# Queries, keys and values from the pixels by merged matrices, with GpSimd adding the positions

**Profile.** The page is one execution under the profiler, slowest core; times in us unless marked ns, Lnnn a source line. Parts: engine busy times, 40 slices in busy tenths (PEclk is TensorE's granted clock), DMA queues, the critical chain, the costliest instruction groups (busy, mean ns, idle before and its releaser), DMA issues. The chain is left out here.

```text
span 1381.2 us, 33034 instructions
## 1 busy us (share of the span) xinstructions
PE 1295.1 (94%) x8946; PEld 1188.9 (86%) x8947; DVE 1184.9 (86%) x3453; ACT 641.1 (46%) x1275; POOL 806.0 (58%) x811
## 2 busy tenths in 40 slices
PE   7799999999999999999999996889999989999995
PEld 6688888888888888888888886889999989999994
DVE  3589999998999989989999898988888878888885
ACT  2122323213223232132231325768877778888882
POOL 1235666656656667566665664655555546665565
PEclk9899999999999999999999999999999999999998
DMA  8501221211212112112121125889999878778872
GB/s 299 180 32 48 73 71 55 88 47 64 79 47 80 63 60 83 47 72 71 52 87 52 63 78 193 282 292 324 334 322 320 297 242 253 249 236 245 246 242 97
DMA packets 84857, 209.34 MB, mean 152 GB/s; under 512 B 15872, under 2 KB 25376, under 8 KB 84256
## 3 DMA queue, kind: packets, MB, share of 16 engines
q1 hardware_dynamic: 58624, 135.20, 31.0%
q0 software_dynamic: 26176, 73.47, 14.1%
HBM read 97.42 MB, written 84.90 MB: 132 GB/s over the span
## 5 line engine op out<-in xcount | busy, mean ns | idle before, releaser
L1407 POOL DMA_INDIRECT records<-rec,place_of x256 | 267.3, 1044 | 130.0 <-issue 67.9
L1646 PE MATMUL pair<-x_hi,w_sb 128*128 128x256 f32 x1152 | 227.7, 290 | 9.3 <-DMA w_sb<-every 8.4
L1667 PE MATMUL pair<-every,g_hi 128*128 x1152 | 223.3, 287 | 9.0 <-DVE raw L1796 6.0
L785 ACT ACTIVATE kt_sb<-pair,key_scale 128x256 f32<-128x256 f32 x128 | 50.1, 474 | 377.0 <-PE pair L551 377.0
L1839 POOL DMA_INDIRECT partial<-raw,row_of x144 | 142.3, 988 | 110.0 <-DVE raw L1796 74.2
L1646 PEld LDWEIGHTS pair<-x_hi,w_sb 128*128 128x128 f32 x1152 | 186.9, 194 | 12.1 <-DMA w_sb<-every 5.4
L1839 POOL DMA_INDIRECT out<-raw,row_of x144 | 144.2, 1002 | 90.2 <-DVE raw L1796 46.0
L1667 PEld LDWEIGHTS pair<-every,g_hi 128*128 128x128 f32 x1152 | 186.9, 194 | 11.2 <-issue 11.0
L1667 PE MATMUL pair<-every,g_lo 128*128 x576 | 164.4, 285 | 0.0
L1646 PE MATMUL pair<-x_lo,w_sb 128*128 128x256 f32 x576 | 164.2, 285 | 0.0
L1709 ACT ACTIVATE pair<-pair,b_sb 128x256 f32<-128x256 f32 x288 | 118.7, 448 | 60.8 <-PE pair L1646 38.4
(11 more groups left out here) (205 smaller groups left out, 3262.6 us busy)
## 6 DMA issues: line engine op xcount, KB each, us to landing
x_in<-records SPq DMA_DIRECT2D x144, 272.0 KB
w_sb<-every SPq DMA_DIRECT2D x72, 512.0 KB
raw<-partial SPq DMA_DIRECT2D x72, 256.0 KB
x_sb<-x_fm SPq DMA_DIRECT2D x32, 512.0 KB, 3.6
records<-rec,place_of POOLq DMA_INDIRECT x258, 2.4
raw<-w SPq DMA_DIRECT2D x16, 256.0 KB, 5.0
records<-pads SPq DMA_DIRECT2D x2, 1904.0 KB
records<-pads SPq DMA_DIRECT2D x14, 272.0 KB
```

The lines of the kernel that those rows point to most:

```text
L1407: pool.indirect_dma_start(records, bass.IndirectOffsetOnAxis(ap=place_of[:, j, n, c:c + 1], axis=0), rec[:, j, c, :], None).then_inc(scatt ...
L1646: mm = pe.matmul(hidden(j)[:, f, rows], w[:, h, k, f * P:(f + 1) * P], x[:, o, k, rows], start=(n == 0), stop=(n == 3 * KC - 1))
L1667: mm = pe.matmul(dst, x[:, o, k, c * P:(c + 1) * P], w, start=(n == 0), stop=(n == 3 * KC - 1))
```

**Old kernel.**

| | us |
|---|---|
| median of 3 runs | 1384.72 (1381.55 to 1387.57) |
| the profiled execution's own time | 1383.03 |
| its span in the trace | 1381.2 |
| PE busy | 1295.1 (94%) |
| DVE busy | 1184.9 (86%) |
| POOL busy | 806.0 (58%) |
| ACT busy | 641.1 (46%) |
| mean granted TensorE clock | 0.984 of full speed |

**Computes.**

```python
h = restored @ dense_w + dense_b              # restored: 16x16 patches of (pixels + pos_emb)
h = concatenate([cls_tok, h], axis=1)         # 1 + 1024 tokens of 256
X = layernorm(h)
Q, K, V = rope(X @ W_Q), rope(X @ W_K), X @ W_V
h = h + ((Q @ K.T) * decay_mask) @ V
t = layernorm(h)
rw, re = top_k(softmax(t @ router_w.T), 2); rw = rw / rw.sum()
h = h + t + sum_e combine[:, e] * (gelu(t @ w1[e] + b1[e]) @ w2[e] + b2[e])
```

**Change tried.** The dense matrix, with its column mean taken out, is multiplied on the chip by the query, key and value matrices before the loop, and keys, queries and values of the loop are made from the split pixels by these products. `pixels_hi` and `pixels_lo` get two buffers each, and `a_hi`, `a_lo`, their transposes and splits go. The positions are added to the pixels, by GpSimd, ahead of the split. The biases of queries and keys are added in the rotation, that of the values by one matmul with two rows per tile; the dense bias is added where h0 is read.

```diff
 # sync: load_x as before
 # tensor
-            def transpose_a(i, j):
-                wait(pe, h1_done, 2 * both(i, j, -2))
-                pe.wait_ge(h0_done, 2 * own(i, j))
-                for k in range(KC):
-                    for c in range(TILES):
-                        mm = pe.transpose(pair[3][:, k, c * P:(c + 1) * P], h0[:, j, c, k * P:(k + 1) * P], ...)
-                    mm.then_inc(at_mm, 1)
             def features(i, j, m):
-                x = (lambda k: a_hi[:, k, :]), (lambda k: a_lo[:, k, :])
+                x = (lambda k: x_hi[j][:, k, :]), (lambda k: x_lo[j][:, k, :])
             def values(i, j):
...
-                    mm = split_product(own_bank(pair[2], pair[3], c), x, w, True)
+                    dst = own_bank(pair[2], pair[3], c)
+                    pe.matmul(dst, ones_row[0:2, :], bias_pair[0:2, :], start=True, stop=False)
+                    mm = split_product(dst, x, w, True, begin=False)
+            def merge(dst, weight):
+                for k in range(KC):
+                    for j in range(KC):
+                        mm = pe.matmul(dst(k), dense_t[:, j, k * P:(k + 1) * P], weight(j), start=(j == 0),
+                                       stop=(j == KC - 1))
+                mm.then_inc(merged_mm, 1)
+            merge(lambda k: pair[1][:, k, :], lambda j: query_key(qkv_sb)[:, :, j, :])
...
+            merge(lambda k: pair[3][:, k, 0:DX], lambda j: value(qkv_sb)[:, j, :])
 # scalar
             def high_x(i, j):
-                act.wait_ge(x_loaded, 16 * own(i, j))
-                wait(act, h0_mm, 2 * own(i, j, -1))
-                wait(act, x_lo_done, own(i, j, -1))
-                act.activation(x_hi[:, :, :], x_sb[:, :, :], ACT.Copy).then_inc(x_hi_done, 1)
+                act.wait_ge(x_summed, own(i, j))
+                wait(act, q_mm, 2 * own(i, j, -2))
+                act.activation(x_hi[j][:, :, :], x_sb[:, :, :], ACT.Copy).then_inc(x_hi_done, 1)
 # scalar, turn
-                if lives(i, j, 1):
-                    split_a(image(i, j, 1), parity(j, 1))
 # vector
-            def add_position(i, j):
+            def take_h0(i, j):
...
-                    dve.tensor_tensor(h0[:, j, 2 * m:2 * m + 2, :], buf[:, :, 0:DX], posw[:, at:at + 2, :], ALU.add)
+                    dve.tensor_tensor(h0[:, j, 2 * m:2 * m + 2, :], buf[:, :, 0:DX],
+                                      bias_sb[:, :].unsqueeze(1).to_broadcast([P, 2, DX]), ALU.add)
             def low_x(i, j):
                 dve.wait_ge(x_hi_done, own(i, j))
-                wait(dve, h0_mm, 2 * own(i, j, -1))
-                dve.tensor_tensor(x_lo[:, :, :], x_sb[:, :, :], x_hi[:, :, :].bitcast(F32), ALU.subtract)
+                wait(dve, q_mm, 2 * own(i, j, -2))
+                dve.tensor_tensor(x_lo[j][:, :, :], x_sb[:, :, :], x_hi[j][:, :, :].bitcast(F32), ALU.subtract)
-            def low_a(i, j):
...
             def rotate(i, j, m):
...
-                    ins = dve.tensor_tensor(dst[:, m, :, :], src[:, :, :],
-                                            rope_sb[:, table, j:j + 1, :].to_broadcast([P, 2, W]), ALU.mult)
+                    for f in range(KC):
+                        ins = dve.scalar_tensor_tensor(dst[:, m, f, :], src[:, f, :], qk_bias[:, 1 - m, f:f + 1],
+                                                       rope_sb[:, table, j, :], ALU.add, ALU.mult)
 # gpsimd
+            def add_position(i, j):
+                pool.wait_ge(x_loaded, 16 * own(i, j))
+                pool.tensor_tensor(x_sb[:, :, :], x_sb[:, :, :], pos_sb[:, :, j * W:(j + 1) * W], ALU.add)\
+                    .then_inc(x_summed, 1)
 # gpsimd, turn
                 if lives(i, j, -2):
                     scatter(image(i, j, -2), j)
+                if lives(i, j, 2):
+                    add_position(image(i, j, 2), j)
                 if lives(i, j, 1):
                     inverse_deviation(0, TILES, both(i, j, 0), first_rstd[:, parity(j, 1), :])
```

More of the change, by code:

```diff
@@ L161, in phase1 @@
         x_sb = sb("x_sb", [P, KC, W])
-        x_hi = sb("pixels_hi", [P, KC, W], F32R)
-        x_lo = sb("pixels_lo", [P, KC, W], F32R)
+        x_hi, x_lo = [None, None], [None, None]
+        x_hi[0] = sb("pixels_hi0", [P, KC, W], F32R)
+        x_lo[0] = sb("pixels_lo0", [P, KC, W], F32R)
         dense_hi = sb("dense_hi", [P, KC, DX], F32R)
         dense_lo = sb("dense_lo", [P, KC, DX], F32R)
-        posw = sb("posw", [P, S // P, DX])
+        pos_sb = sb("pos_sb", [P, KC, S])
+        sb("pixels_end", [P, 64])
         qkv_hi = sb("qkv_hi", [P, QKV], F32R)
         qkv_lo = sb("qkv_lo", [P, QKV], F32R)
-        a_hi = sb("a_hi", [P, KC, W], F32R)
-        a_lo = sb("a_lo", [P, KC, W], F32R)
+        x_hi[1] = sb("pixels_hi1", [P, KC, W], F32R)
+        x_lo[1] = sb("pixels_lo1", [P, KC, W], F32R)
         rope_sb = sb("rope_sb", [P, 4, NJ, W])
@@ L214, in phase1 @@
         before_states = z_sb[:, 1:, :, :].rearrange("p c k n -> p (c k n)")
-        pos_sb = before_states[:, 0:KC * S].rearrange("p (k s) -> p k s", k=KC)
-        qkv_sb = before_states[:, KC * S:KC * S + QKV]
+        qkv_sb = before_states[:, 0:QKV]
         def query_key(buf):
@@ L268, in phase1 @@
         s0 = sb("s0", [P, 1])
+        dense_c, bias_c = by_cos[:, 0, :, D:2 * D], by_cos[:, 1, :, D:D + P]
+        a0_t = by_sin[:, 1, 1, 0:D].rearrange("p (k n) -> p k n", k=KC)
+        sums = sb("sums", [P, KC + 1])
+        qk_bias = sb("qk_bias", [P, 2, KC])
+        bias_hi = sb("bias_hi", [P, DX], F32R)
+        bias_pair = sb("bias_pair", [P, DX], F32R)
+        ones_row = sb("ones_row", [P, P], F32R)
         early_loaded, loaded = sem("early_loaded"), sem("loaded")
@@ L274, in phase1 @@
         half_set = sem("half_set")
-        mean_set, mean_mm, centred = sem("mean_set"), sem("mean_mm"), sem("centred")
+        mean_set, sums_done, centred = sem("mean_set"), sem("sums_done"), sem("centred")
+        x_summed, merged_mm, ones_set = sem("x_summed"), sem("merged_mm"), sem("ones_set")
+        bias_mm, bias_split = sem("bias_mm"), sem("bias_split")
         qkv_split = sem("qkv_split")
@@ L288, in phase1 @@
         cls_normed, normed = sem("cls_normed"), sem("normed")
-        at_mm, a_hi_done, a_lo_done = sem("at_mm"), sem("a_hi_done"), sem("a_lo_done")
+        at_mm, cls_turned = sem("at_mm"), sem("cls_turned")
         q_mm, k_mm, v_mm = sem("q_mm"), sem("k_mm"), sem("v_mm")
@@ L454, in tensor, with split_product @@
         def tensor(pe, experts):
-            def split_product(dst, x, w, x_stationary, low_ready=None):
+            def split_product(dst, x, w, x_stationary, begin=True):
                 passes = [(k, 0, b) for k in range(KC) for b in (1, 0)] + [(k, 1, 0) for k in range(KC)]
                 for n, (k, a, b) in enumerate(passes):
-                    if a == 1 and k == 0 and low_ready:
-                        low_ready()
                     lhs, rhs = (x[a](k), w[b](k)) if x_stationary else (w[b](k), x[a](k))
-                    mm = pe.matmul(dst, lhs, rhs, start=(n == 0), stop=(n == len(passes) - 1))
+                    mm = pe.matmul(dst, lhs, rhs, start=(begin and n == 0), stop=(n == len(passes) - 1))
                 return mm
@@ L489, in project @@
                 for c in range(TILES):
-                    x = [lambda k, half=half: half[:, k, c * P:(c + 1) * P] for half in (x_hi, x_lo)]
+                    x = [lambda k, half=half: half[:, k, c * P:(c + 1) * P] for half in (x_hi[j], x_lo[j])]
                     w = [lambda k, half=half: half[:, k, :] for half in (dense_hi, dense_lo)]
@@ L522, in features @@
                          for half in (qkv_hi, qkv_lo)]
-                    low_ready = (lambda: pe.wait_ge(a_lo_done, 2 * both(i, j))) if m == 1 and f == 0 else None
-                    split_product(dst[:, f, :], x, w, False, low_ready).then_inc(done, 1)
+                    split_product(dst[:, f, :], x, w, False).then_inc(done, 1)
             def values(i, j):
@@ L529, in values @@
                 for c in range(TILES):
-                    x = [lambda k, half=half: half[:, k, c * P:(c + 1) * P] for half in (a_hi, a_lo)]
+                    x = [lambda k, half=half: half[:, k, c * P:(c + 1) * P] for half in (x_hi[j], x_lo[j])]
                     w = [lambda k, half=half: value(half)[:, k, :] for half in (qkv_hi, qkv_lo)]
-                    mm = split_product(own_bank(pair[2], pair[3], c), x, w, True)
+                    dst = own_bank(pair[2], pair[3], c)
+                    pe.matmul(dst, ones_row[0:2, :], bias_pair[0:2, :], start=True, stop=False)
+                    mm = split_product(dst, x, w, True, begin=False)
                     if c % 2:
@@ L622, in tensor @@
             mm.then_inc(router_mm, 1)
+            pe.wait_ge(centred, 1)
             for j in range(KC):
                 for k in range(KC):
-                    mm = pe.transpose(pair[3][:, 0, j * D + k * P:j * D + (k + 1) * P],
-                                      dense_sb[:, k, j * P:(j + 1) * P], ident_sb[:, :])
```

(178 more changed lines are left out.)

8 lines of the change are left out of this document (removed).

**Predicted.** The prediction took a ring through GpSimd's scatters and addition, ScalarE's split and VectorE's turn as the bound: 33.2 us a turn, 7.9 us more, times 28 is 222 us, less about 5 us, giving 1603 us, range 1565 to 1650.

**Outcome.** New time over old: 1.1374, so slower.

| | us |
|---|---|
| before, median of 4 runs beside it | 1384.88 (1381.55 to 1387.57) |
| with the change, median of 4 runs | 1574.64 (1573.82 to 1577.05) |
| ratio | 1.1374, 95% interval 1.1346 to 1.1403 |
| span of the profiled execution with the change | 1575.2 |

The change makes the kernel slower by 13.7%, 189.8 us.

A forecast was written before the change was run, and what follows sets the result against it.

The forecast's parts named there:

- this ring: Half-image loop: scatters, addition, pixels_hi, pixels_lo, both rotations and router to the next scatters close one turn, 33.2 us.
- a turn of 33.2 us: Half-image loop: sum of the chained terms, 7.9 us more per turn; turns 2 to 29, 28 x 7.9 = 222 us.
- the 5 us that it took off: The start, the first turns and the last may give back about 5 us.
- The turn of before that it started from: Half-image loop before: 25.27 us, between the first scatters of two turns (513.18 and 538.45).
- The eight scatters: GpSimd, ahead of the addition: 10.84 us per turn, the last scatter over at 524.02.
- From `pixels_lo` to the next first scatter: VectorE's row up to the release of the next scatters: 17.75 us (520.70 to 538.45), carried over from before.
- The rotations: VectorE: eight passes of 512 columns instead of four of 1024, adding about 0.7 us a turn.
- the addition: GpSimd, behind the eight scatters and ahead of the pixel split: about 2.54 us, two passes.
- ScalarE's split: ScalarE's pixels_hi, waiting for GpSimd's addition: 1.08 us, with hand-overs of about 0.3 us besides.
- clear of the ring: Opposite case: addition outside the closed chain saves some 1 us per turn, kernel near 1355 us; chance of faster 0.05.
- four short matmuls: TensorE: they come in for the value bias as eight h0 transposes (1.04 us) leave; net worth under 1 us a turn.
- The granted clock: TensorE: its clock might fall in the new gaps; the range's upper side, to 1650 us, allows for it.

**Why the prediction was right, and which terms missed.**

**The cause.** The main cause of the 189.8 us is the order of GpSimd's work. The addition of positions stands behind eight scatters, ScalarE's split of the pixels (`pixels_hi`) waits for it, VectorE begins its turn with the low half of that split (`pixels_lo`), and the places that release the next scatters are late in VectorE's turn. This closes a ring over one turn of the first stage. It was shown in both directions: with the addition put ahead of the scatters and nothing else changed, the changed kernel took 1427.8 us instead of 1574.6; with a pass of 1.9 us put behind the scatters of the old kernel, that took 1549.7 us instead of 1387.5. The wait and the addition's own length were told apart as well: with the addition cut to 0.23 us and left in its place the mean turn was 29.21 us, with a bare signal that waited for no scatter it was 25.83 us, and with the whole addition 31.63 us. The prediction said this ring, and a slower kernel, from the order of the program and the trace of before.

**The sum.** The prediction had a turn of 33.2 us, 7.9 us more than before, times 28, and 1603 us (its terms, with the 5 us that it took off, add up to 1602); the mean turn came out as 31.63 us, 6.63 us more than 25.00, and the kernel at 1574.6 us, within the range. The turn of before that it started from, 25.27 us, was one of the longer ones. Its mechanism held, and two terms were too long.
- The eight scatters were put at 10.84 us from a turn in which one of them took 1.85 us. With the change they took 9.92 us (526.66 to 536.58). In 27 of the 28 turns the first and the last of them start 9.0 us apart, in one 10.9 us.
- From `pixels_lo` to the next first scatter 17.75 us were carried over and 0.7 us added for the rotations, 18.45 us; it took 17.64 us (509.02 to 526.66 us) in one turn, and 18.66 us in the next, with a wait of 0.96 us for TensorE's retention in it. The rotations did grow by about 0.7 us. But the router, the choice of experts between them, shrank from 5.29 us to 4.42 us: its small operations no longer ran beside GpSimd's key rotation to the same extent. Of VectorE's groups between 300 and 700 us, before

```profile
L1025 DVE TENSOR_TENSOR hit<-iota_sb,chosen 128x64 f32<-128x64 f32 x16 | 18.0, 1124 | 0.6
L1022 DVE TENSOR_TENSOR chosen<-idx 128x4 f32<-128x4 uint32 x32 | 17.8, 593 | 0.6
...
L1015 DVE TENSOR_TENSOR below<-lg,top 128x32 f32<-128x32 f32 x16 | 3.1, 192 | 0.6
```

and with the change

```profile
L997 DVE TENSOR_TENSOR below<-lg,top 128x32 f32<-128x32 f32 x12 | 8.9, 746 | 0.4
L1004 DVE TENSOR_TENSOR chosen<-idx 128x4 f32<-128x4 uint32 x24 | 8.2, 378 | 0.4
L1007 DVE TENSOR_TENSOR hit<-iota_sb,chosen 128x64 f32<-128x64 f32 x12 | 2.7, 225 | 0.4
```

the last number before the second bar is the mean length in ns: `hit` fell from 1124 to 225 and `chosen`, of which a turn has two, from 593 to 378, and `below` rose from 192 to 746. In the turns read each is long where GpSimd works beside it.

The other terms fit: the addition took 2.42 us for 2.54, ScalarE's split 1.06 us for 1.08. From the first scatter to `pixels_lo` it is 13.65 us (526.66 to 540.31); with the 17.64 us the ring comes to 31.29 us.

```profile
509.02 1.23 DVE L895 TENSOR_TENSOR pixels_lo<-x_sb,pixels_hi 128x1024 fp32r<-128x1024 f32 x1 [6.96 <-ACT pixels_hi L752]
```

**What the prediction had wrong.** It held that the change, clear of the ring, would save some 1 us a turn and end near 1355 us. This did not enter its sum. With the addition ahead of the scatters the turn was 26.49 us against 25.00, and the kernel 1427.8 us: slower still. The step that failed is the price of the "four short matmuls" for the value bias. Each delays TensorE by about 0.5 us: with them a tile of the values takes 1.24 us (532.53 to 533.77, the first pair of rows), and before it took 0.73 us (519.96 to 520.69, the second pair).

```profile
532.53 0.38 PE L528 MATMUL pair<-bias_pair,ones_row 2*128 2x264 f32 x1
533.77 0.38 PE L528 MATMUL pair<-bias_pair,ones_row 2*128 2x264 f32 x1
```

```profile
519.96 0.28 PE L463 MATMUL pair<-qkv_lo,a_hi 128*128 128x264 f32 x1
520.69 0.28 PE L463 MATMUL pair<-qkv_lo,a_hi 128*128 128x264 f32 x1
```

That is 2 us a turn for eight transposes that had taken 1.04 us. With the bias matmuls taken out as well the kernel came to 1399.8 us, 28 us or 1.09 us a turn less. The other 0.40 us a turn over the kernel before are open; candidates are the longer rotations, and the cast of the places, which takes 1.96 us instead of 0.17 beside the addition. The start did not give back time either: the first of the loop's scatters starts at 117.7 us, and before at 113.4 us. Where the prediction took off 5 us, some 4 us came on top of the 28 longer turns.

**What was on the path and what wasn't.** Under the ring the bias matmuls cost hardly anything: the changed kernel without them took 1569.0 us, with the same turn. The costs don't add; the ring hides TensorE's. The granted clock fell from 0.984 to 0.947, as allowed for on the upper side of the range, but it fell where TensorE waited (to 0.50 behind an idle stretch of 4.05 us), and its effect on the ring was small: between 150 and 1000 us VectorE waited seven times for the retention, 5.3 us in all (below: total, times, longest).

```profile
DVE h L936 <- PE pair L583: 5.3, 7, 1.0
```

**What to carry to other kernels.**

Before an operation is given to an engine with time to spare, read where in that engine's order it will stand, what it waits behind there, and who waits for it: GpSimd was busy 58% of the time before, and a 2.4 us addition cost 5.8 us a turn (31.63 us against 25.83 with a bare signal in its place), because it pulled ten microseconds of scatters into the chain. If the waiting engine also feeds what stands ahead, the ring's length is the new turn, and it can be summed from the trace of before. Price a small added matmul by what it delays, not by its columns, and look for it again once the larger wait is gone.

**What the runs showed of the hardware.**

- A small VectorE operation can be held until GpSimd's operation beside it ends. With the addition ahead of the scatters, the cast of the places, begun at 513.82, took 1.96 us and not 0.17 and ended at 515.78, while GpSimd's addition ran from 513.34 to 515.74. The Trainium skill, on the page "SBUF — State Buffer", section "SBUF: two separate sides", says that GpSimd and those VectorE operations that use two ports or have two inputs in SBUF take a shared port pair as an exclusive lock, and that the one that comes later blocks until the other's instruction is over. This trace agrees, to within 0.04 us. In the same page's section "Who interferes with whom" the Trainium skill has `tensor_reduce` as never contending on this chip. The reduce at 513.56, in the midst of the addition, did take its usual 0.22 us.
- A matmul of 2 x 128 by 2 x 264 is not cheaper than a full one. The timeline of TensorE in the changed kernel has it at 0.38 us; the next matmul starts 0.32 us after its start and is itself longer, where full ones of the same width start 0.12 us apart and take 0.28 us.

```profile
532.53 0.38 PE L528 MATMUL pair<-bias_pair,ones_row 2*128 2x264 f32 x1
532.85 0.39 PE L470 MATMUL pair<-qkv_lo,pixels_hi 128*128 128x264 f32 x1
533.07 0.28 PE L470 MATMUL pair<-qkv_hi,pixels_hi 128*128 128x264 f32 x1
533.20 0.28 PE L470 MATMUL pair<-qkv_lo,pixels_hi 128*128 128x264 f32 x1
```

- A bare semaphore increment in GpSimd's program passed scatters that stand ahead of it: with it in place of the addition ScalarE was released by 502.74 us, and the last of those scatters ended at 510.33 us. An addition of 0.23 us in the same place waited for all eight: the last ended at 531.96 us, and it began at 531.97.
- After 4.05 us without work TensorE did the first half of the retention at the lower of its two levels: the stretches of the changed kernel below (busy times, then the granted clock, the share of the DMA engines and GB/s) have 0.50 of full speed, which is 1.2 GHz, and then 0.88 on the way back to 2.4 GHz.

```profile
544.40:549.80 5.40, 5.40 (x12) 4.21 (x13) 5.08 (x26) 0.23 (x1) 2.34 (x2) 0.50 0.01 4
549.80:553.00 3.20, 3.20 (x15) 2.71 (x14) 2.31 (x6) 0.00 (x0) 1.68 (x2) 0.88 0.00 0
```
